# Gate and up products with the weights stationary, their weights fetched per tile, and more idle products on TensorE

### Which function is being tuned?

```python
logits = jnp.einsum('th,eh->te', t, gate_w)
top_vals, top_idx = jax.lax.top_k(logits, TOP_K)
rw = jax.nn.softmax(top_vals, axis=-1)
comb = comb.at[jnp.arange(T)[:, None], top_idx].add(rw)
for e in range(NUM_EXPERTS):
    g = jnp.einsum('th,ih->ti', t, gate_proj[e])
    u = jnp.einsum('th,ih->ti', t, up_proj[e])
    oe = jnp.einsum('ti,hi->th', jax.nn.silu(g) * u, down_proj[e])
    out = out + comb[:, e:e + 1] * oe
return h + out.reshape(B, S, H)
```

### What does the change do?

Gate and up now take a 128 x 128 block of weights as the stationary operand and the turned rows (128 columns) as the moving one, so that the hidden layer comes out already turned; its turns on TensorE and their copy on ScalarE are gone, and the hidden product is written straight to where down reads it. The gate and up weights are fetched for each tile anew, 2 MB in four DMAs from ScalarE's queue, in two places, two tiles ahead; only the down weights stay in a ring, now of five. Down no longer shares its ring with them. In the order of TensorE's program, gate and up of a half tile now alternate with down of the half before it. Before the first tile TensorE no longer waits for the table of weights. Idle products: 1 after the path's sums, 4 before the expansion, 8 before the ranks, 6 in place of 5 before the second marks, 6 in place of 2 before the first tile. The core of the diff (declarations, and the same reordering in VectorE's loop, are left out):

```diff
+        def load_gate_up(queue, e, p, q):
+            for k, proj in enumerate((gate_proj, up_proj)):
+                queue.dma_start(gate_up_w[:, p, k, :, q * 512:(q + 1) * 512],
+                                proj.rearrange("e p (c f) -> p e c f", c=HC)[:, e, :, q * 512:(q + 1) * 512]
+                                ).then_inc(s_gw[p][q], 16)
...
-            def load_expert(e):
-                r = weights[:, e % RING, :]
-                n = HC * F
-                sp.dma_start(r[:, 0:n], gate_proj[e]).then_inc(s_w[e % RING], 16)
-                sp.dma_start(r[:, n:2 * n], up_proj[e]).then_inc(s_w[e % RING], 16)
-                sp.dma_start(r[:, 2 * n:3 * n], down_proj[e]).then_inc(s_w[e % RING], 16)
-
+            def load_down(e):
+                r = e % RING
+                sp.dma_start(down_w[:, r * DW:(r + 1) * DW], down_proj[e]).then_inc(s_w[r], 16)
+
+            for q in range(2):
+                load_gate_up(sp, slice(0, 1), 0, q)
             for e in range(RING):
-                load_expert(e)
+                load_down(e)
...
             def silu(n, q):
-                act.wait_ge(s_gu, n + 1)
+                act.wait_ge(s_gate, n + 1)
                 if not isinstance(n, int) or n >= 2:
                     act.wait_ge(s_hid, n - 1)
                 nc.scalar.activation(act_g[:, q, :], bank[q][:, :], ACT.Silu).then_inc(s_silu, 1)
 
-            def copy_hidden(n, q):
-                act.wait_ge(s_ht, n + 1)
-                if not isinstance(n, int) or n >= 2:
-                    act.wait_ge(s_down, n)
-                nc.scalar.activation(hidT[:, q, :, :], bank[4 + q][:, :].rearrange("p (f j) -> p f j", f=4),
-                                     ACT.Copy).then_inc(s_htc, 1)
+            def load_tile(t, p):
+                e = act.value_load(table[0:1, 0, bass.ds(t, 1)], min_val=0, max_val=NE - 1)
+                for q in range(2):
+                    if not isinstance(t, int) or t >= 2:
+                        act.wait_ge(s_gu, 2 * t - 3 + q)
+                    load_gate_up(act, bass.ds(e, 1), p, q)
 
             act.wait_ge(s_table, 1)
             used = act.value_load(ends_i[0:1, NE - 1:NE], min_val=NE, max_val=NT)
 
             def tile(t, p):
                 with act.If(t < used):
+                    silu(2 * t, 0)
                     silu(2 * t + 1, 1)
-                    copy_hidden(2 * t, 0)
-                    with act.If(t + 1 < used):
-                        silu(2 * t + 2, 0)
-                    copy_hidden(2 * t + 1, 1)
-
+                    with act.If(t + 2 < used):
+                        load_tile(t + 2, p)
+
+            load_tile(1, 1)
             silu(0, 0)
             silu(1, 1)
-            copy_hidden(0, 0)
-            silu(2, 0)
-            copy_hidden(1, 1)
+            load_tile(2, 0)
...
             def hidden(n, q):
                 dve.wait_ge(s_silu, n + 1)
+                dve.wait_ge(s_gu, n + 1)
                 if not isinstance(n, int) or n >= 2:
-                    dve.wait_ge(s_ht, n - 1)
-                nc.vector.tensor_tensor(hid[:, q, :], act_g[:, q, :], bank[2 + q][:, :], ALU.mult).then_inc(s_hid, 1)
+                    dve.wait_ge(s_down, n)
+                nc.vector.tensor_tensor(hidT[:, q, :, :], act_g[:, q, :].rearrange("p (f j) -> p f j", f=4),
+                                        bank[2 + q][:, :].rearrange("p (f j) -> p f j", f=4), ALU.mult).then_inc(s_hid, 1)
...
             last.then_inc(s_sums, 1)
+            keep_awake(1)
             pe.wait_ge(s_at, 1)
...
+            keep_awake(4, 7)
             for g in range(PG):
                 pe.wait_ge(s_stage, g + 1)
...
+            keep_awake(8)
             pe.wait_ge(s_pick, 1)
...
-            keep_awake(5)
+            keep_awake(6)
             pe.wait_ge(s_heavy, 1)
...
             pe.wait_ge(s_index, 1)
-            pe.wait_ge(s_table, 2)
 
             pe.sem_inc(s_down, 1)
...
-            def gate_up(n, q, p, at):
+            def gate_up(n, q, p, loads):
+                pe.wait_ge(s_gw[p][q], 32 * loads)
                 if not isinstance(n, int) or n >= 2:
                     pe.wait_ge(s_hid, n - 1)
-                for k in range(2):
-                    for c in range(HC):
-                        nc_o = (k * HC + c) * F + q * 512
-                        last = nc.tensor.matmul(bank[2 * k + q][:, :], tT[:, p, c, :], wflat[:, bass.ds(at + nc_o, 512)],
-                                                start=(c == 0), stop=(c == HC - 1))
-                last.then_inc(s_gu, 1)
-
-            def first_half(t, p):
-
-                e, at = expert(t), place_of(t)
-                pe.wait_ge(s_ready, e + 1)
-                pe.wait_ge(s_in, t + 1)
-                gate_up(2 * t, 0, p, at)
-
-            def turn_hidden(n, q):
+                for k, ready in ((0, s_gate), (1, s_gu)):
+                    for f in range(4):
+                        for c in range(HC):
+                            o = (4 * q + f) * 128
+                            last = nc.tensor.matmul(bank[2 * k + q][:, f * ST:(f + 1) * ST], gate_up_w[:, p, k, c, o:o + 128],
+                                                    tT[:, p, c, :], start=(c == 0), stop=(c == HC - 1))
+                    last.then_inc(ready, 1)
+
+            def down(n, q, t, at):
                 pe.wait_ge(s_hid, n + 1)
-                if not isinstance(n, int) or n >= 2:
-                    pe.wait_ge(s_htc, n - 1)
+                if q == 0:
+                    pe.wait_ge(s_ready, expert(t) + 1)
+                    if not isinstance(t, int) or t >= 1:
+                        pe.wait_ge(s_o, t)
                 for f in range(4):
-                    last = nc.tensor.transpose(bank[4 + q][:, f * ST:(f + 1) * ST], hid[:, q, f * 128:(f + 1) * 128],
-                                               ident[:, :])
-                last.then_inc(s_ht, 1)
-
-            def down(n, q, t, p, at):
-                pe.wait_ge(s_htc, n + 1)
-                if q == 0 and (not isinstance(t, int) or t >= 1):
-                    pe.wait_ge(s_o, t)
-                for f in range(4):
-                    o = 2 * HC * F + (4 * q + f) * H
+                    o = (4 * q + f) * H
                     last = nc.tensor.matmul(bank[6][:, 0:H], hidT[:, q, f, :],
-                                            wflat[:, bass.ds(at + o, H)], start=(q == 0 and f == 0), stop=(q == 1 and f == 3))
+                                            down_w[:, bass.ds(at + o, H)], start=(q == 0 and f == 0), stop=(q == 1 and f == 3))
                 last.then_inc(s_down, 1)
 
+            keep_awake(6)
+            turn_in(0, 0, 1)
+            pe.wait_ge(s_in, 1)
+            gate_up(0, 0, 0, 1)
+            turn_in(1, 1, 1)
+            pe.wait_ge(s_table, 2)
+            gate_up(1, 1, 0, 1)
             used = pe.value_load(ends_i[0:1, NE - 1:NE], min_val=NE, max_val=NT)
-
-            def tile(t, p, loads):
-
+            down(0, 0, 0, place_of(0))
+
+            def tile(t, p, loads, next_loads):
                 with pe.If(t < used):
-                    here = place_of(t)
-                    gate_up(2 * t + 1, 1, p, here)
+                    pe.wait_ge(s_in, t + 1)
+                    gate_up(2 * t, 0, p, loads)
+                    down(2 * t - 1, 1, t - 1, place_of(t - 1))
                     with pe.If(t + 1 < used):
-                        turn_in(t + 1, 1 - p, loads)
-                    turn_hidden(2 * t, 0)
-                    down(2 * t - 1, 1, t - 1, 1 - p, place_of(t - 1))
-                    with pe.If(t + 1 < used):
-                        first_half(t + 1, 1 - p)
-                    turn_hidden(2 * t + 1, 1)
-                    down(2 * t, 0, t, p, here)
+                        turn_in(t + 1, 1 - p, next_loads)
+                    gate_up(2 * t + 1, 1, p, loads)
+                    down(2 * t, 0, t, place_of(t))
                 with pe.Else():
                     with pe.If(t - 1 < used):
-                        down(2 * t - 1, 1, t - 1, 1 - p, place_of(t - 1))
-
-            keep_awake(2)
-            turn_in(0, 0, 1)
-            first_half(0, 0)
-            here = place_of(0)
-            gate_up(1, 1, 0, here)
-            turn_in(1, 1, 1)
-            turn_hidden(0, 0)
-            first_half(1, 1)
-            turn_hidden(1, 1)
-            down(0, 0, 0, 0, here)
+                        down(2 * t - 1, 1, t - 1, place_of(t - 1))
```

More of the change, by code:

```diff
@@ L45 @@
 EPS = 1e-5
-RING = 3
+RING = 5
 IDLE = 12
@@ L52 @@
 MT = -(-NB * J // ST)
-EW = 3 * HC * F
+GW = 2 * HC * F
+DW = FC * H
 def align_and_route(nc, x, ctx_t, ctx_n, ln, attn_t, gate_t, gate_proj, up_proj, down_proj, out):
@@ L67, in align_and_route @@
         normed = nc.dram_tensor("normed_rows", (NB * J, H), F32, kind="Internal").ap()
-        weights = sb("weights", [128, RING, EW])
+        weights = sb("weights", [128, 2 * GW + RING * DW])
         big = sb("big", [128, W, BR])
@@ L154, in align_and_route @@
         tile_e = sb("tile_e", [128, NT])
```

(81 more changed lines are left out.)

### What does the profiler show before the change?

The page is one execution under the profiler, slowest core; times in us unless marked ns, Lnnn a source line. Parts: engine busy times, 40 slices in busy tenths (PEclk is TensorE's granted clock), DMA queues, the critical chain, the costliest instruction groups (busy, mean ns, idle before and its releaser), DMA issues.

```text
span 379.4 us, 5298 instructions
## 1 busy us (share of the span) xinstructions
PE 290.2 (76%) x1228; PEld 194.8 (51%) x1229; DVE 171.4 (45%) x847; ACT 117.7 (31%) x408; POOL 55.5 (15%) x74
## 2 busy tenths in 40 slices
PE   4994666610028987835799999999999999999991
PEld 1773644510026674634446656656656656656661
DVE  3573888989996768349122212212212212212210
ACT  1473122238775237630122212212212212212210
POOL 8000000000000002202102112221212221211111
PEclk9798699965558899655799999999999999999998
DMA  8912989991000000050100117762816401192102
GB/s 197 214 47 82 123 266 268 421 407 64 1 1 3 0 0 1 2 167 13 36 14 14 17 28 256 262 219 39 332 28 246 141 16 26 14 320 54 14 2 27
DMA packets 21521, 41.52 MB, mean 109 GB/s; under 512 B 9353, under 2 KB 16873, under 8 KB 17969
## 3 DMA queue, kind: packets, MB, share of 16 engines
q1 hardware_dynamic: 14370, 36.01, 28.6%
q0 software_dynamic: 3072, 4.20, 6.8%
q10 hardware_dynamic: 4060, 1.10, 1.9%
HBM read 36.38 MB, written 4.91 MB: 109 GB/s over the span
## 4 chain that ended last, share of the span: by engine, by line
PE 39%; DVE 23%; issue 19%; DMA 10%; ACT 4%; POOL 3%; POOLq 0%; SPq 0%; ACTq 0%; DVEq 0%
PE bank L1307 15%; DMA out<-big,target 7%; PE bank L1333 6%; DVE cost L800 5%; PE bank L1169 5%; DVE reach L858 4%; PE bank L1208 3%; DVE cost L795 2%; POOL out L482 2%; PE bank L1133 2%; DVE shared L796 2%; DVE below L840 2%; PE bank L1323 2%; DVE reach L837 2%; ACT xT L611 1%
## 5 line engine op out<-in xcount | busy, mean ns | idle before, releaser
L1307 PE MATMUL bank<-weights,big 128*128 x256 | 116.7, 600 | 1.6 <-DVE big L1046 1.0
L1307 PEld LDWEIGHTS bank<-weights,big 128*128 128x128 f32 x256 | 49.1, 193 | 50.9 <-issue 49.4
L649 ACT ACTIVATE cost<-bank 128x512 f32<-128x512 f32 x32 | 19.1, 597 | 146.1 <-PE bank L1307 146.1
L1333 PE MATMUL bank<-weights,big 128*128 x256 | 60.7, 380 | 0.7 <-DVE big L1060 0.5
L1054 DVE TENSOR_TENSOR cost<-cost,bank 128x512 f32<-128x512 f32 x32 | 21.9, 683 | 63.7 <-ACT cost L649 63.7
L1333 PEld LDWEIGHTS bank<-weights,big 128*128 128x128 f32 x256 | 46.1, 190 | 6.2 <-issue 1.3
L1169 PE MATMUL bank<-attn_w,ident 128*128 128x256 f32 x58 | 18.5, 488 | 35.4 <-DVE reach L858 33.7
L1046 DVE TENSOR_SCALAR big<-bank,ln_w 128x128 f32<-128x128 f32 x32 | 11.7, 406 | 68.0 <-PE bank L1296 68.0
L1169 PEld LDWEIGHTS bank<-attn_w,ident 128*128 128x128 f32 x58 | 14.2, 251 | 38.4 <-issue 35.7
L464 POOL DMA_INDIRECT cost<-normed_rows,fetch x16 | 16.4, 1022 | 118.0 <-PE bank L1296 92.3
L482 POOL DMA_INDIRECT out<-big,target x16 | 25.3, 1583 | 55.4 <-DVE big L1060 55.4
(11 more groups left out here) (222 smaller groups left out, 389.6 us busy)
## 6 DMA issues: line engine op xcount, KB each, us to landing
weights<-gate_proj SPq DMA_DIRECT2D x8, 1024.0 KB, 5.0
weights<-up_proj SPq DMA_DIRECT2D x8, 1024.0 KB, 7.5
weights<-down_proj SPq DMA_DIRECT2D x8, 1024.0 KB, 9.8
shared<-ctx_t SPq DMA_DIRECT2D x7, 300.0 KB, 6.6
ctxn<-ctx_n SPq DMA_DIRECT2D x2, 1024.0 KB, 13.2
distance_rows<-turned SPq DMA_DIRECT2D x6, 143.8 KB
ctxn<-ctx_n SPq DMA_DIRECT2D x1, 840.0 KB, 18.4
xs<-x SPq DMA_DIRECT2D x1, 800.0 KB
```

The costliest lines, as they stand in the source:

```text
L649: nc.scalar.activation(act_g[:, q, :], bank[q][:, :], ACT.Silu).then_inc(s_silu, 1)
L1307: last = nc.tensor.matmul(bank[2 * k + q][:, :], tT[:, p, c, :], wflat[:, bass.ds(at + nc_o, 512)], start=(c == 0), stop=(c == HC - 1))
L1333: last = nc.tensor.matmul(bank[6][:, 0:H], hidT[:, q, f, :], wflat[:, bass.ds(at + o, H)], start=(q == 0 and f == 0), stop=(q == 1 and f = ...
```

### What were the times without the change?

| what | value |
|---|---|
| median of 3 runs | 380.67 us (380.23 to 381.64) |
| the profiled execution: its time, its span | 381.17 us, 379.4 us |
| TensorE busy: matmul, weight load | 290.2 us (76%), 194.8 us (51%) |
| VectorE, ScalarE busy | 171.4 us (45%), 117.7 us (31%) |
| gate and up (L1307), 256 pieces | 116.7 us busy |
| down (L1333), 256 pieces | 60.7 us busy |
| turns of the hidden rows (L1323), 128 | 19.2 us busy |
| one tile's input turn (L1296) on the chain | 0.22 us |
| expansion (L1208) on the chain | 12.18 us |
| moved by DMA over the span | 41.52 MB, 109 GB/s |
| mean granted clock | 0.879 |

### What was predicted before the run?

The prediction took TensorE's stream to bound the kernel from the first tile to the end. Its sum was 380.7 - 13 (tiles) + 1 (idle products) = 368.7 us; it predicted 368.5 us, range 361 to 378.

### Did it help?

Change in run time: -3.3%.

The changed kernel takes 368.33 us (median of 4 runs, 367.78 to 370.43), against 381.15 us for the kernel before in the same comparison (380.23 to 382.46): 12.8 us less, a ratio of 0.9671 with a 95% interval of 0.9622 to 0.972. The profiled execution took 368.09 us, its span is 366.4 us.

The account below looks back on a forecast made before the run.

Parts of the forecast that it names:

- the tiles: Loop of sixteen tiles: each falls from about 11.5 to 10.7 us, about 0.8 us saved, 13 us in all.
- all else: Outside the tiles: idle products delay the ranks and marks, a higher clock gives time back; net about 1 us lost.
- TensorE's stream sets every tile: Loop: half tiles of 3.43 us gate and up, 0.44 us turns, 1.73 us down, one directly behind the other.
- the turns of the hidden rows are the time that goes: Each tile: the change removes the turns of the hidden rows from TensorE, 0.88 us of a tile.
- 7.0 us a tile for gate and up: Changed tile: gate and up as 64 pieces of 128 columns, 7.0 of the tile's 10.7 us.
- about 11.5 us: Tile of the kernel before: two half tiles plus 0.22 us of input turn, put at about 11.5 us.
- no wait from 2 MB a tile: Weight fetches in the loop: about 200 GB/s, one tile ahead; no wait expected, at most slower row fetches.
- 12.2 us a tile: Strongest rival, in the loop: weights in 2 KB rows arrive too slowly, TensorE waits, kernel about 391 us; slower given 0.13.
- a net loss of 1 us: Idle products and start of the tiles: delays against time won back by the clock, net about 1 us lost.
- 2 to 4 us lost at the eight idle products before the ranks: Before the ranks: 16 pieces at half clock need 5 to 6.8 us against a 2.84 us wait; 2 to 4 us delay.
- up to 0.9 us at one more before the second marks: Before the weight marks: one idle product more costs 0.4 to 0.9 us.
- 2 to 3 us won by the clock: Expansion (12.18 against 10.2 us) and first sixteen gate and up pieces (8.74 against 6.86 us): full clock returns 2 to 3 us.

Follow-up runs that it names:

- the later comparison: The changed kernel unaltered, measured again on the chip of the run with small fetches: 369.11 us (4 runs, 367.56 to 371.98).

### Why was the prediction right, and where two of its terms were off?

The kernel took 368.3 us against 368.5 us forecast, but two terms of the sum were off in opposite directions: the tiles gave 3.4 us less than forecast, all else 3.5 us more. The mechanism of the tiles was right; that the two errors cancelled is luck.

**What bounds the loop, and the main cause.** The prediction said that TensorE's stream sets every tile and that the turns of the hidden rows are the time that goes. That held. The main cause of the 12.8 us is that 16 x 8 turns left TensorE: 32 half tiles x 0.44 us = 14.1 us, of which the longer gate and up products took 4.5 us back. With turns of the same size put back, and nothing behind them, the kernel took 382.3 us, 13 to 14 us more than the changed kernel's 368.3 to 369.1 us, and was no longer faster than the kernel before (380.2 us beside it).

**The weight loads hide.** 32 pieces of 128 columns, each with its own load, take 3.57 us, 112 ns each. A piece of 512 columns takes 429 ns and one of 256 takes 216 ns, so by estimate 256 columns stream in 213 ns and 128 in 107 ns: all that stands above the streaming is 5 ns a piece. The kernel before had this already in its forward pass, where two pieces of 138 columns with fresh weights take 0.23 us to the next start, at most 0.12 us each, at a granted clock of 1.00, and 138 columns stream in 0.115 us by the same estimate. Where little streams over a load, a piece takes far longer than its streaming: pieces of 8 columns, each with a load of 100 columns, start 88 ns apart at a granted clock of 1.00 (the logits of the changed kernel, from 153.07 to 153.60 us in six steps), against 7 ns by the estimate.

**The size of that term was wrong.** The sum takes 7.0 us a tile for gate and up, a term that no run shows; they took 7.14 us, 64 pieces of 112 ns, and the tile before was 11.42 us, which is what the prediction's own terms add up to, and not the about 11.5 us that it went on with. So a tile gave 0.59 us and not about 0.8 us: gate and up took 32 x 0.14 = 4.5 us more, which leaves 14.1 - 4.5 = 9.6 us, where the prediction had 13 us.

**The fetches cost nothing.** The prediction expected no wait from 2 MB a tile, and feared 12.2 us a tile if the weights came slowly. With an eighth of the bytes the kernel took 370.0 us beside 369.1 us, and a tile 10.86 us in both.

**The idle products and the start of the tiles.** The prediction gave this part a net loss of 1 us: 2 to 4 us lost at the eight idle products before the ranks and up to 0.9 us at one more before the second marks, against 2 to 3 us won by the clock in the expansion and in the first gate and up products. The parts named were right in sign and about in size: the eight, at a granted clock of 0.54, delay the ranks by 3.5 us (7.9 us from the last logits to the ranks, 4.3 us with them taken out), the one more before the second marks cost 0.85 us (5.30 for 4.45 us), the expansion came down from 12.2 to 10.4 us (granted clock 0.87 and 1.00; no run shows the 10.2 us of the sum), and the first gate and up products lost 0.3 us to their stream and not 1.9 us (7.41 us for 7.14 us of work, before 8.74 us for 6.86 us). What the sum left out is that the clock also stayed up through the attention products behind the expansion, worth another 1.8 us. So up to the first gate and up product the changed kernel gained nothing: counted from the idle products ahead of the walk's sums, it starts there after 74.3 us in both kernels. From that product to the last down product it took 174.2 us in place of 186.3 us, 12.1 us less: 9.6 us by the stream, 1.6 us by the clock in the first gate and up products, and 0.9 us of short waits, 0.3 us of them among the first tiles (0.26 for 0.53 us) and 0.5 us ahead of the last down products, where TensorE no longer waits for VectorE. These waits belong to the new order of the program and stood in no term of the forecast. The forecast's 1 us of loss was thus a gain of 2.5 us, which covered the 3.4 us that the tiles gave too little. What is left of the 12.8 us, 0.7 us, is of the size of the scatter: the profiled execution came to the idle products ahead of the walk's sums 1.0 us earlier than the kernel before (110.05 for 111.01 us), but a second one of the same changed kernel came there at 111.63 us.

**What was not seen.** The idle products of the change are worth nothing in the kernel before (380.3 against 380.2 us) and cost 3 to 4 us in the new one: with the tiles changed and the idle products left as they were the kernel took 365.3 us, against 368.3 and 369.1 us in two measurements of the changed kernel. The prediction did not see that 1.68 us without a product had stood on the chain ahead of the first input turn: 0.7 us of waiting for the table of slot weights, which the change drops, and 1.0 us that is, by the order of the program, the reading of the count of tiles, which it moves behind the first gate and up products. No run separates the two. The six idle products put in their place take that back (2.67 us on the chain). Nor did it see that the first gate and up products run at a granted clock of 1.00 without the six (3.84 us for the first 32 pieces with six idle products and with two). In the kernel before, TensorE was busy 1.34 us of the three from 182 to 185 us, at a granted clock of 1.00, and the clock was 0.53 in the next three, under the first gate and up products. Where that gap was filled with six idle products, or was gone with the new order of the program, the clock stayed at 1.00. Why the clock also rose earlier with the tiles alone changed, during the idle products before the second marks (3.61 us for ten pieces at 0.62, against 4.45 us at 0.50 in the kernel before), is not settled: one profile shows it.

### What carries over to other kernels?

Where TensorE sets the pace, choose the operand order so that a product's output is already laid out as the next product wants it; here a turn of 128 columns took 110 ns, 107 ns of it streaming by estimate, and a float32 weight load for every 128 moving columns left a piece 5 ns above its streaming. Look where a fetch ends relative to its use, not at how many bytes it moves: 214 GB/s in place of 130 GB/s were free here, as each fetch landed after 6 to 7 us of a tile's 10.8 us. Idle products must end before the operand that follows them is ready; count them at the clock that is granted at that place, since eight that took 3.5 us at 1.00 behind the expansion took 6.5 us at 0.54 ahead of the ranks. Take them out one place at a time to see what each costs: here only the eight ahead of the ranks were taken out alone (2.0 to 2.8 us gained), and how the rest of the 3 to 4 us divides among the other places was not measured.

### What did the runs show of the hardware?

The granted clock did not fall at the same place in each execution, although the work ahead is the same. Without the eight idle products ahead of the ranks, the attention products at 148.9 us took 3.43 us (granted clock 0.53), and with the turns put back the same products took 3.55 us (0.52); in the changed kernel, whose code is the same up to there, they took 1.97 us (1.00). Four runs of the changed kernel took 367.78, 368.09, 368.58 and 370.43 us at mean granted clocks of 0.899, 0.895, 0.890 and 0.886: among these four, the longer run has the lower clock. Among the four of the later comparison it is not so throughout: 371.98 us came with 0.890 and 370.43 us with 0.885.

The pieces took a little more than their streaming at a granted clock of 1.00. Pieces of 512 and 256 columns take 429 and 216 ns (3.43 and 1.73 us for eight), 213 ns apart. If 213 ns is what 256 columns stream, an estimate from these two, 3 ns are left for both. The turns of the hidden rows, 128 columns with fresh weights each, took 0.44 us for four, 110 ns, 3 ns above the 107 ns of the same estimate. The gate and up pieces of 128 columns took 112 ns, 5 ns above; why these pay more than the others is open.
